# Loading the next pair and the residual by halves at fixed steps of attention, and a layer's weights first

**Profiler page.** One profiled execution on the slowest core, in us unless ns is written; L12 is line 12 of the kernel. 1 busy time (PEld: TensorE's weight loads), 2 busy tenths in 40 slices (PEclk: granted clock), 3 DMA queues, 4 the chain that ended last, 5 costly groups with the idle time before them and its releaser, 6 DMA issues.

```text
span 4918.8 us, 167454 instructions
## 1 busy us (share of the span) xinstructions
PE 4399.6 (89%) x69572; PEld 3527.6 (72%) x69572; DVE 3684.5 (75%) x8857; ACT 2131.2 (43%) x3774; POOL 949.7 (19%) x1221
## 2 busy tenths in 40 slices
PE   7999799999988999999889999999898999999687
PEld 5777577777776777777767777777677777777465
DVE  7888677777767777777777777777778777777456
ACT  3333344444444444444444444444444434444333
POOL 4444111111111111111111111111111111111355
PEclk9999799999999999999989999999999999999799
DMA  2222211111111111111211111111122222222253
GB/s 66 69 69 72 60 46 46 46 46 46 46 52 49 42 49 46 46 45 46 52 38 37 43 51 49 47 49 49 26 63 56 58 62 62 54 62 70 58 145 90
DMA packets 401315, 271.04 MB, mean 55 GB/s; under 512 B 20381, under 2 KB 382613, under 8 KB 400629
## 3 DMA queue, kind: packets, MB, share of 16 engines
q1 hardware_dynamic: 380149, 194.00, 14.6%
q10 hardware_dynamic: 20480, 67.13, 5.6%
HBM read 125.01 MB, written 68.94 MB: 39 GB/s over the span
## 4 chain that ended last, share of the span: by engine, by line
PE 56%; DVE 19%; ACT 10%; issue 9%; SPq 2%; DMA 1%; POOL 1%; ACTq 1%; DVEq 0%; POOLq 0%
PE ps L547 11%; PE ps L599 6%; PE ps L624 6%; PE ps L611 5%; PE ps L497 5%; PE ps L583 5%; PE ps L529 4%; DVE Vd L1113 4%; ACT qf L846 3%; PE ps L563 3%; ACT kT L856 2%; PE ps L442 2%; PE ps L752 2%; PE ps L471 2%; DVE QC L1136 1%
## 5 line engine op out<-in xcount | busy, mean ns | idle before, releaser
L1155 DVE TENSOR_REDUCE mx<-ps 128x8 f32<-128x512 f32 x640 | 439.2, 686 | 494.2 <-PE ps L599 446.7
L547 PE MATMUL ps<-QA,RA 128*128 128x32 bf16 x8192 | 676.6, 177 | 73.1 <-ACT relT L883 24.1
L547 PEld LDWEIGHTS ps<-QA,RA 128*128 128x128 bf16 x8192 | 628.7, 96 | 106.9 <-issue 42.4
L547 PE MATMUL ps<-QC,RC 128*128 128x32 bf16 x8192 | 670.7, 177 | 8.1 <-issue 8.1
L547 PE MATMUL ps<-QA,RB 128*128 128x32 bf16 x8192 | 670.9, 177 | 3.8 <-issue 3.7
L547 PEld LDWEIGHTS ps<-QA,RB 128*128 128x128 bf16 x8192 | 630.1, 96 | 12.4 <-issue 11.0
L547 PEld LDWEIGHTS ps<-QC,RC 128*128 128x128 bf16 x8192 | 627.8, 96 | 5.1 <-issue 5.1
L1411 POOL TENSOR_SCALAR rstd<-mv 128x4 f32<-128x4 f32 x320 | 84.4, 264 | 2782.1 <-DVE mv L1041 2536.9
L923 ACT ACTIVATE PT<-ps 128x512 f32<-128x512 f32 x640 | 381.4, 596 | 518.8 <-PE ps L611 518.6
L624 PE MATMUL ps<-Vd,PT 128*64 128x66 f32 (+1 forms) x10240 | 448.2, 232 | 25.6 <-DVE osb L1172 23.2
L1159 DVE TENSOR_TENSOR S<-ps,mx 128x512 f32<-128x512 f32 x640 | 442.5, 691 | 21.9
(11 more groups left out here) (176 smaller groups left out, 9268.7 us busy)
## 6 DMA issues: line engine op xcount, KB each, us to landing
xs<-a_scr SPq DMA_DIRECT2D x64, 512.0 KB, 6.3
xr<-a_scr SPq DMA_DIRECT2D x64, 512.0 KB, 6.5
a_scr<-xr SPq DMA_DIRECT2D x48, 512.0 KB
t_scr<-xr SPq DMA_DIRECT2D x32, 512.0 KB, 4.0
QC<-QA ACTq DMA_DIRECT2D x64, 256.0 KB, 3.7
QA<-QA ACTq DMA_DIRECT2D x64, 256.0 KB, 3.4
QC<-kE ACTq DMA_DIRECT2D x64, 256.0 KB, 3.6
QA<-kE ACTq DMA_DIRECT2D x64, 256.0 KB, 5.2
```

Of the source, the lines that this page charges most:

```text
L547: last = nc.tensor.matmul(dst, r[:, hp, 2 * (WIN - 1 - t):2 * (2 * WIN - 1 - t)], q[:, hp // 2, hp % 2, t, :], start=i == 0, stop=i == 2, ...
L1155: own.made(nc.vector.tensor_reduce(mx[:, n % 2, :], bank, AX_X, ALU.max))
```

**Timings so far.**

| what | value |
| --- | --- |
| median of 3 runs | 4918.0 us (4914.52 to 4923.77) |
| the profiled execution | 4920.59 us, span 4918.8 us |
| TensorE (PE) busy | 4399.6 us, 89% |
| VectorE (DVE) busy | 3684.5 us, 75% |
| ScalarE (ACT) busy | 2131.2 us, 43% |
| mean granted TensorE clock | 0.95 |
| DMA | 271.04 MB, mean 55 GB/s |
| chain that ended last | PE 56%, DVE 19%, ACT 10%, issue 9%, SPq 2%, DMA 1% |
| xs<-a_scr | 64 issues of 512 KB, 6.3 us to landing |
| xr<-a_scr | 64 issues of 512 KB, 6.5 us to landing |

**Reference program.**

```python
def helper(x, i):
    x = x + _swin(_ln(x, ln1g[i], ln1b[i]), Wqkv[i], Wout[i], bout[i], Wrel[i], rcb[i], rpb[i], pos)
    h = _ln(x, ln2g[i], ln2b[i]) @ W1[i].T + b1[i]
    h = jax.nn.relu(_dwconv(h, Wdw[i], bdw[i]))
    return x + h @ W2[i].T + b2[i]
for j in range(NL // 2):
    x = helper(x, 2 * j)
    x = jnp.roll(x, -HALF, axis=1)
    x = helper(x, 2 * j + 1)
    x = jnp.roll(x, HALF, axis=1)
```

**Change tried.**

`sp_load_at` waits, before each 512 KB half, until the scores of a given step of the running pass are ready, and then issues that half. The halves of `xs` go at steps 2 and 4, those of `xr` at steps 9 and 11. The passes of the last layer keep their old load of `xr`. In the last pass of each other layer `load_start` now stands ahead of both loads.

```diff
+        XS_AT = (2, 4)
+        XR_AT = (9, 11)
+
+        def sp_load_at(sp, dst, done, at, it, src, row0, step):
+            for i in range(2):
+                sp.wait_ge(s_ready.sem, s_ready.at(it, at[i]))
+                apart(sp)
+                sp.dma_start(dst[:, i * 8:(i + 1) * 8, :], tile_rows(src, row0 + i * step)).then_inc(done.sem, 16)
+
@@ last_pass
                     if p < pairs - 1:
                         sp.wait_ge(xn_ready.sem, xn_ready.at(lt, NB))
-                        sp_load(sp, a_scr, (p + 1) * (2 * ROWS) + par * SHIFT, ROWS)
+                        sp_load_at(sp, xs, x_in, XS_AT, lt + pairs, a_scr, (p + 1) * (2 * ROWS) + par * SHIFT, ROWS)
@@ the other layers, all passes but the last
                         sp.wait_ge(xn_ready.sem, xn_ready.at(lt, NB))
                         apart(sp)
-                        sp_load(sp, a_scr, (b + 1) * (2 * ROWS) + par * SHIFT, ROWS)
+                        sp_load_at(sp, xs, x_in, XS_AT, lt + pairs, a_scr, (b + 1) * (2 * ROWS) + par * SHIFT, ROWS)
                         sp.wait_ge(stored_a, pairs * 32 + lt * 96)
                         apart(sp)
-                        sp_load_xr(sp, a_scr, b * (2 * ROWS) + par * SHIFT, ROWS)
+                        sp_load_at(sp, xr, xr_in, XR_AT, lt + pairs, a_scr, b * (2 * ROWS) + par * SHIFT, ROWS)
                         sp.wait_ge(xo_ready.sem, xo_ready.at(lt, NB))
                         store(lt, par, b * 2 * ROWS)
@@ the other layers, last pass
                     sp.wait_ge(stored_a, pairs * 32 + lt * 96)
-                    sp_load_xr(sp, a_scr, (pairs - 1) * (2 * ROWS) + par * SHIFT, ROWS)
                     it = lt + pairs
                     sp.wait_ge(xn_ready.sem, xn_ready.at(lt, NB))
                     sp.wait_ge(q_taken.sem, q_taken.of(it, lt, CH * NB))
                     sp.wait_ge(k_ready.sem, k_ready.of(it, lt, CH * NB))
                     sp.wait_ge(v_ready.sem, v_ready.at(it, NW // 4))
-                    sp_load(sp, a_scr, (1 - par) * SHIFT, ROWS)
                     load_start(l + 1)
+                    sp_load_at(sp, xs, x_in, XS_AT, it, a_scr, (1 - par) * SHIFT, ROWS)
+                    sp_load_at(sp, xr, xr_in, XR_AT, it, a_scr, (pairs - 1) * (2 * ROWS) + par * SHIFT, ROWS)
                     sp.wait_ge(xo_ready.sem, xo_ready.at(lt, NB))
```

**Estimate beforehand.** The prediction took TensorE to bound the attention layers, 32 passes of about 120 us. From 4918 us it took 40 (issue waits), 20 (weights' waits) and 12 (clock), giving 4846 us, range 4805 to 4895.

**Outcome.** The edit saved 1.5% of the run time.

| | before | after |
| --- | --- | --- |
| median | 4920.89 us (4 runs, 4914.52 to 4941.61) | 4847.61 us (4 runs, 4844.08 to 4854.27) |
| ratio | | 0.9845, 95% interval 0.9814 to 0.9877 |
| span of the profiled execution | 4918.8 us | 4846.9 us |
| PE busy / rest of the span | 4399.6 / 519.2 us | 4373.7 / 473.2 us |
| mean granted clock | 0.950 | 0.959 |

The kernel became 73 us faster. TensorE's work is the same in both (69572 matmuls). The profiled spans differ by 71.9 us: 46.0 us is idle time of TensorE, and 25.9 us is busy time, the same matmuls in less time at a higher mean clock. The clock gain is not one of a lucky execution: in the 21 executions of before that ran beside the experiments the mean clock was 0.945 to 0.954, in the eight of the change 0.955 to 0.960.

What follows compares the result with a forecast made beforehand.

Steps and rivals of the forecast that it cites:

- The main cause: Attention, end of the DMA burst: TensorE's issue waits, 68 us, were taken for instructions arriving late behind the transfers.
- Issue waits, about 40 of 68 us: Ahead of attention's bias, score and relative-position matmuls: about 40 of 68 us back, the burst falling to the store alone.
- Waits for the weights, 20 us: Three layer ends: TensorE's waits for w_att, about 20 us, should vanish with the weights ahead of both loads.
- The clock, 12 us: After the weights' waits: granted clock 0.50 for about 8 us, worth about 4 us each, 12 in all.
- xs in time: Before VectorE's statistics at 2093.2: xs lands with some 5 us left, so nothing was charged.
- The other side: halves that each stall TensorE: Amid attention: each half load costs half of 1.3 us, 40 us over 31 passes, giving 4933 us; chance of slower 0.06.

**Why the prediction held, point by point.**

It gave 4846 us with a range of 4805 to 4895; 4847.61 us was measured. The total is closer than its terms, whose errors cancelled.

**The main cause: shown.** The prediction took TensorE's waits for nothing named (issue) at the end of the DMA burst for instructions that arrive late behind the transfers, an inference from their place. The runs bear it out. Spreading the loads of the ordinary passes alone, with the layer ends as before, gave 4865.73 us, 51 us of 73. In the trace of before no instruction packet begins for 5.4 us while xr streams in, and TensorE goes on 1.4 us after the late one has landed; all 25 idle times of over 1 us that before has 10 to 25 us after the start of a pass end 1.27 to 1.65 us after such a packet. With 2 MB of transfers, half of them useless, put together at step 9 of 21 passes the kernel took 4874.48 us, 27 more than the change, and idle times of this kind appeared there, 15.5 us where the change has none. Where a late packet waits is not shown, as the profile doesn't tell when it was asked for.

**Issue waits, about 40 of 68 us.** Measured: 67.9 to 24.0 us, 43.9 back. The term was right. How much would come back was a guess, though, not worked out.

**Waits for the weights, 20 us.** The prediction expected TensorE's wait for the next layer's weights to vanish at the three layer ends. Mechanism right, size too large. The wait fell from 20.5 to 1.5 us (600 to 4600 us of either trace), but new issue waits of 6.1 us in all arose on the same matmuls, so 13 us came back. The steps that the halves of `xs` wait for have passed by then, so both go out right behind the weights, and each of the three waits ends 1.25 to 1.30 us after an instruction packet. A kernel with the reordering alone took 4904.1 us, 13 us less than the before beside it.

**The clock, 12 us.** This term was mis-sized: it charged the clock only for the layer ends, at 4 us each. TensorE's busy time for the same matmuls fell by 25.9 us, the mean granted clock rose from 0.950 to 0.959. The short stalls of ordinary passes cost clock too: behind a stretch with TensorE busy 2.03 of 4 us the next was granted 0.57. The trace of before held such a stretch, and the prediction left it out of the sum. Between 10 and 45 us of a pass, the three layer ends aside, TensorE's busy time at the 1.2 GHz level fell from 89 to 28 us (19 in a second trace of the change). In the layer's last passes (10 to 80 us of each of the three) it fell from 38 to 15 us, but only to 34 in that second trace. Elsewhere in the passes it rose by some 31 us (14 in the second trace), so not all of the gain was kept.

Idle time, priced at 40 + 20 = 60 us, fell by 46.0: of the 57 us that the waits for instructions and weights gave back, a part returned in other waits (TensorE's waits for ScalarE at L850 grew from 14.4 to 21.3 us). 46.0 + 25.9 is the 71.9 us between the spans, and 60 + 12 happened to be the same 72. That is luck.

By the clock's records the time at the 1.2 GHz level is 487 us before and 395 us after. The Trainium skill, TensorE: Matmul & The Clock Gate, Terms, puts the penalty of throttled time at that time times the share of pulses withheld, half here; an estimate by it is (487 - 395) / 2 = 46 us. The busy time shows 25.9, and the measurement decides. Part of the difference is that TensorE was idle in 24 of those 92 us; half of the other 68 would be 34 us, so the rest of it stays open.

**xs in time.** The prediction left 5 us between the landing of `xs` and VectorE's statistics; in the pass that was read it was 8 us.

**The other side: halves that each stall TensorE.** The prediction's way to a slower kernel, 4933 us, had each half cost half of the burst's 1.3 us; it took the layer ends at 25 us where the sum has 32. Around steps 9 to 11, where the halves of `xr` are issued, the changed kernel has no idle time of over 0.6 us put down to issue in 31 passes, so they show no cost. The same bytes as whole loads of 1 MB at steps 2 and 9 took 4863.3 us against 4845.41 for the change beside it: halving is worth 18 of the 75 us between before and the change there.

**What to carry to other kernels.**

A long instruction stream is itself a DMA customer. When TensorE idles for 1 to 2 us with nothing named as releaser, look whether a burst of transfers has just ended, and read the instruction queue in the stretch before. Spread prefetches over the steps of the consumer in pieces of 0.5 MB, only early enough to be in time, even where bandwidth and landing time look harmless; and price an avoided stall with the clock that can follow it. The 0.5 MB and the steps are those of this kernel; smaller pieces were not tried.

**What the runs showed of the hardware.**

- TensorE takes an instruction packet of 16.4 KB about every 4.2 us in full attention. In before's 25 idle times TensorE ran dry 5.2 to 7.8 us after the last packet before the late one had landed: what it held then, that packet included, lasted so long.
- The cost of a burst grows with its length: pieces of 0.5 MB at steps 9 and 11 showed none; two loads of 1 MB instead of four halves cost 18 us in the kernel; 2 MB at one step cost 27 to 29 us, or 31 to 33 with each kernel taken from the before beside it.
- In the profiled execution with 2 MB at step 2 the mean clock was 0.949 and TensorE busy 4408.7 us, 35 us more than in the change, while its idle time was only 10 us more (483.3 against 473.2). Most of what that execution lost, it lost to the clock and not to the waits, and this was not expected. It is the slowest of the four; the others had clocks of 0.955 to 0.958. The busy time at the 1.2 GHz level grew in the part of a pass where the stalls stood, from 28 to 68 us, and in the three last passes, from 15 to 43 us.
